# V product moved behind the turns of q and k, the feed-forward work spread over one more unit, and a new order of VectorE, ScalarE and GpSimd work in a six-layer local-attention stage

## What was changed

On TensorE the V product becomes a function of its own and goes from behind the q and k product to between the turns of q and k and the scores. The turn of the probabilities goes behind the scores. The feed-forward products move by one unit: variance to g = 1, up products 0 and 1 to g = 2, up product 2 to g = 3 (now in `p_v`), down to the end of g = 1. The loop over the scores has `par` innermost. On ScalarE the copy of V and the square of the first tile go behind the copies of qT and kT, and GELU goes from the end of g = 3 to the end of g = 0 of the next n. On VectorE the maxima and the differences go ahead of the norms, the three short steps of the inverse deviation go ahead of the rotation, and the residuals go to the end of a unit. GpSimd works with finer steps, and the gated product (`fh`) goes to g = 1.

```diff
@@
                         pe.wait_ge(sq_ok, (4 * n + g) * TILES)
                     if before and j == 1:
                         pe.wait_ge(rot_ok, (4 * n + g) * TILES)
+                    if j == 1 and has(n, g, 3):
+                        values_ready(n, g)
                     pe.matmul(p_qk[j][:], xs[:, j * 128:(j + 1) * 128], wqkv[:, bass.ds(base, QK)],
                               start=True, stop=True).then_inc(qk_mm, 1)
-                if has(n, g, 3):
-                    values_ready(n, g)
+
+            def project_v(n, g):
+                base = g * GC if whole(n) else ((n >> 3) & 1) * (GROUPS * GC) + g * GC
+                before = has(n, g, 1)
                 if before:
                     pe.wait_ge(v_ok, 4 * n + g)
-                    if g == 2 and live(n - 2):
+                    if g == 3 and live(n - 2):
                         pe.wait_ge(up_ok, FCH * (n - 2) + 1)
-                    if g == 1 and live(n - 3):
+                    if g == 0 and live(n - 3):
+                        pe.wait_ge(up_ok, FCH * (n - 2))
+                    if g == 2 and live(n - 3):
                         pe.wait_ge(ffn_ok, n - 2)
                 for j in range(TILES):
                     last = pe.matmul(p_v[:, j * VC:(j + 1) * VC], xs[:, j * 128:(j + 1) * 128],
@@
                     pe.wait_ge(x_ok, u - 2)
                 if g == 0 and live(n - 2):
                     pe.wait_ge(xc_ok, n - 1)
-                if g == 1 and live(n - 2):
+                if g == 2 and live(n - 2):
                     pe.wait_ge(var_ok, n - 1)
-                if g == 2 and live(n - 2):
+                if g == 3 and live(n - 2):
                     pe.wait_ge(up_ok, FCH * (n - 2) + 2)
-                if g == 3 and live(n - 2):
-                    pe.wait_ge(up_ok, FCH * (n - 2) + 3)
                 pe.wait_ge(qkn_ok, (u + 1) * TILES)
...
-                for par in range(2):
-                    rows = slice(64 * par, 64 * par + 64)
-                    for hp in range(2):
-                        for r in range(2):
-                            for q in range(4):
-                                col = (hp * 2 + r) * 2 * WIN
-                                t = (4 * (q // 2) + 2 * r + q % 2) * WIN
+                for hp in range(2):
+                    for r in range(2):
+                        col = (hp * 2 + r) * 2 * WIN
+                        for q in range(4):
+                            t = (4 * (q // 2) + 2 * r + q % 2) * WIN
+                            for par in range(2):
+                                rows = slice(64 * par, 64 * par + 64)
                                 last = pe.matmul(p_s[q * WIN:(q + 1) * WIN, par, col:col + 2 * WIN],
...
             def feed_forward(n, g):
-                if g == 0 and live(n - 2):
+                if g == 1 and live(n - 2):
                     pe.wait_ge(xq_ok, n - 1)
                     q_out(n, g)
                     pe.wait_ge(xc_ok, n - 1)
                     pe.matmul(p_a[:, 0:T], ones[:], xq[:], start=True, stop=True).then_inc(var_mm, 1)
-                if g == 1 and live(n - 2):
+                if g == 2 and live(n - 2):
                     pe.wait_ge(xn_ok, n - 1)
                     pe.wait_ge(in_w1, 32 * loads(n, 2))
                     v_out(n, g)
+                    if live(n - 3):
+                        pe.wait_ge(ffn_ok, n - 2)
                     up(n - 2, 0, p_v)
                     q_out(n, g)
-                    pe.wait_ge(var_ok, n - 1)
                     up(n - 2, 1, p_a)
-                if g == 2 and live(n - 2):
-                    q_out(n, g)
-                    pe.wait_ge(up_ok, FCH * (n - 2) + 2)
-                    up(n - 2, 2, p_a)
+                if g == 3 and live(n - 2):
+                    v_out(n, g)
+                    pe.wait_ge(up_ok, FCH * (n - 2) + 1)
+                    up(n - 2, 2, p_v)
...
 
             def mean(n, g):
                 if g == 3 and live(n - 1):
                     pe.wait_ge(xf_ok, n)
                     q_out(n, g)
                     if live(n - 2):
-                        pe.wait_ge(up_ok, FCH * (n - 1))
+                        pe.wait_ge(up_ok, FCH * (n - 2) + 2)
                     pe.matmul(p_a[:, 0:T], ones[:], xf[:], start=True, stop=True).then_inc(mu_mm, 1)
 
             def down(n, g):
-                if g == 0 and live(n - 3):
+                if g == 1 and live(n - 3):
                     pe.wait_ge(fh_ok, n - 2)
                     pe.wait_ge(in_w2, 32 * loads(n, 3))
                     v_out(n, g)
@@
...
                     values(n, g)
                 if has(n, g, 1):
                     turn(n, g)
+                if has(n, g, 0):
+                    project_v(n, g)
+                if has(n, g, 1):
+                    scores(n, g)
                 if has(n, g, 2):
                     turn_probs(n, g)
-                down(n, g)
-                if has(n, g, 1):
-                    scores(n, g)
                 mean(n, g)
                 if has(n, g, 3):
                     out_proj(n, g)
                 feed_forward(n, g)
+                down(n, g)
...
+            def squares_back(n, g):
+                act.wait_ge(rot_ok, (4 * n + g) * TILES + 1)
+                act.activation(sq[:, 0, :], p_qk[0][:], ACT.Square).then_inc(sq_ok, 1)
+
+            def values_in(n, g):
+                u = 4 * n + g
                 act.wait_ge(v_mm, u + 1)
                 if live(n - 1):
                     act.wait_ge(pv_mm, u - 3)
                 act.activation(vn[:, g, :, :].rearrange("p j c -> p (j c)"), p_v[:], ACT.Copy).then_inc(v_ok, 1)
-                act.wait_ge(rot_ok, u * TILES + 1)
-                act.activation(sq[:, 0, :], p_qk[0][:], ACT.Square).then_inc(sq_ok, 1)
...
+
+            def turned_k(n, g):
+                u = 4 * n + g - 1
                 act.wait_ge(kT_mm, u + 1)
                 act.activation(kT[:, :, WIN:WIN + T], p_b[:].rearrange("p (a t) -> p a t", a=2), ACT.Copy).then_inc(kT_ok, 1)
...
             def variance(n, g):
-                if g == 0 and live(n - 2):
+                if g == 1 and live(n - 2):
...
             def gelu(n, g):
-                if g == 3 and live(n - 2):
-                    act.wait_ge(up_ok, FCH * (n - 1))
+                if g == 0 and live(n - 3):
+                    act.wait_ge(up_ok, FCH * (n - 2))
...
@@
                     turned_out(n, g)
                 if has(n, g, 1):
                     turned(n, g)
+                if has(n, g, 1):
+                    turned_k(n, g)
+                if has(n, g, 0):
+                    squares_back(n, g)
                 feed_forward(n, g)
+                if has(n, g, 0):
+                    values_in(n, g)
                 normalised(n, g)
                 if has(n, g, 0):
                     inverse_norms(n, g)
+                up_out(n, g, 2, 0, p_v)
                 if has(n, g, 2):
                     turned_probs(n, g)
-                up_out(n, g, 1, 0, p_v)
                 if has(n, g, 1):
                     exps(n, g)
+                up_out(n, g, 3, 2, p_v)
+                gelu(n, g)
+                up_out(n, g, 2, 1, p_a)
                 variance(n, g)
-                up_out(n, g, 1, 1, p_a)
-                up_out(n, g, 2, 2, p_a)
-                gelu(n, g)
...
-            def rotate(n, g):
+            def rotate(n, g, j):
                 u = 4 * n + g
                 lay = layer(n) * (TILES * 256)
                 if has(n, g, 1):
...
+                    dve.wait_ge(qkn_ok, u * TILES - TILES + j + 1)
+                if j == 0:
+                    dve.wait_ge(qk_mm, u * TILES + 1)
+                else:
+                    dve.wait_ge(sq_ok, u * TILES + 1)
...
+                dve.tensor_tensor(c, q, table(0, 0, HD), ALU.mult)
+                dve.tensor_tensor(s[:, :, :, 0:32], q[:, :, :, 32:64], table(1, 0, 32), ALU.mult)
+                dve.tensor_tensor(s[:, :, :, 32:64], q[:, :, :, 0:32], table(1, 32, 64), ALU.mult).then_inc(rot_ok, 1)
+
...
+            def length(n, g, j):
+                u = 4 * n + g
+                if j == 1:
+                    if has(n, g, 1):
...
+                else:
+                    dve.wait_ge(sq_ok, u * TILES + 2)
+                    dve.tensor_reduce(ss[:, 0, :], sq[:, 0, :].rearrange("p (h d) -> p h d", d=HD), AX.X, ALU.add).then_inc(n_ch, 1)
+                    dve.wait_ge(n_ch, 3 * u + 1)
+                    dve.tensor_scalar(ss[:], ss[:], 1e-24, None, ALU.max).then_inc(ss_ok, 1)
+
+            def shift(n, g):
+                if g == 3 and live(n + 1):
+                    dve.wait_ge(v_mm, 4 * n + 4)
...
-            def softmax(n, g):
+            def maxima(n, g):
                 u = 4 * n + g - 1
                 dve.wait_ge(s_mm, u + 1)
                 s = p_s.rearrange("p a (q c) -> p a q c", c=2 * WIN)
                 dve.tensor_reduce(smax[:], s, AX.X, ALU.max).then_inc(mx_ch, 1)
...
+            def differences(n, g):
```

(89 more changed lines are left out.)

## The program it belongs to

```python
def shift_tokens(t):
    a, s = jnp.split(t, 2, -1)
    s = jnp.pad(s, ((0, 0), (1, 0), (0, 0)))[:, :-1]
    return jnp.concatenate([a, s], -1)
def attn_layer(x, Wqkv, qs, ksc, Wo):            # 16 heads of 64, windows of 32
    q, k, v = jnp.split(x @ Wqkv, 3, -1)         # each brought to (b, heads, n, 64)
    q = l2norm(q) * qs
    k = l2norm(k) * ksc
    q = q * cos * scale + rotate_half(q) * sin * scale
    k = k * cos * inv + rotate_half(k) * sin * inv
    out = local_attention(q, k, v)               # each window sees itself and the one before
    return out.transpose(0, 2, 1, 3).reshape(b, n, INNER) @ Wo
def ffn_layer(x, g, bln, W1, b1, W2, b2):
    mu = x.mean(-1, keepdims=True)
    var = ((x - mu) ** 2).mean(-1, keepdims=True)
    xn = (x - mu) / jnp.sqrt(var + 1e-05) * g + bln
    a, gate = jnp.split(xn @ W1 + b1, 2, -1)     # 341 wide each
    return a * jax.nn.gelu(gate, approximate=False) @ W2 + b2
for i in range(DEPTH):                           # DEPTH = 6
    x = attn_layer(shift_tokens(x), ...) + x
    x = ffn_layer(shift_tokens(x), ...) + x
```

## Baseline

| | before |
|---|---|
| median of 3 runs | 2502.23 us (2502.08 to 2505.84) |
| the profiled execution | 2505.53 us, span 2503.7 us |
| TensorE matmul busy | 2210.1 us, 88% |
| TensorE weight load busy | 1662.1 us, 66% |
| VectorE busy | 1925.7 us, 77% |
| ScalarE busy | 1474.2 us, 59% |
| GpSimd busy | 1285.1 us, 51% |

### Profiler output for the unedited kernel

The page is one execution under the profiler, slowest core; times in us unless marked ns, Lnnn a source line. Parts: engine busy times, 40 slices in busy tenths (PEclk is TensorE's granted clock), DMA queues, the critical chain, the costliest instruction groups (busy, mean ns, idle before and its releaser), DMA issues.

```text
span 2503.7 us, 100933 instructions
## 1 busy us (share of the span) xinstructions
PE 2210.1 (88%) x38761; PEld 1662.1 (66%) x38761; DVE 1925.7 (77%) x6272; ACT 1474.2 (59%) x3309; POOL 1285.1 (51%) x1346
## 2 busy tenths in 40 slices
PE   5888889886499999999999999999999999999995
PEld 3766677665266766766666666766766666666663
DVE  4666667655488888888888888888888888888882
ACT  1222222222267777777777777777777777777774
POOL 3000000000366666666666666666666666666661
PEclk9655555555699999999999999999999999999997
DMA  2000000000300001100011000100011000110000
GB/s 69 2 3 3 3 3 2 3 2 2 100 28 28 26 23 58 34 26 22 26 59 32 24 26 26 61 28 26 22 29 65 22 26 26 32 32 26 26 22 21
DMA packets 44965, 68.48 MB, mean 27 GB/s; under 512 B 14804, under 2 KB 22668, under 8 KB 43664
## 3 DMA queue, kind: packets, MB, share of 16 engines
q1 hardware_dynamic: 43648, 65.42, 8.5%
q10 hardware_dynamic: 1168, 1.06, 0.1%
HBM read 21.37 MB, written 1.05 MB: 9 GB/s over the span
## 4 chain that ended last, share of the span: by engine, by line
PE 32%; DVE 17%; ACT 12%; issue 11%; DVEq 1%; POOL 1%; ACTq 1%; SPq 0%; DMA 0%; POOLq 0%
PE p_qk L787 6%; PE p_b L895 4%; PE p_so L859 4%; PE p_so L881 4%; PE p_a L911 3%; PE p_v L798 3%; DVE t_smax L1162 3%; PE p_a L822 2%; ACT t_qT L1001 2%; DVE t_sinp L1138 2%; PE p_v L911 2%; DVE t_ssub L1166 2%; ACT L1071 2%; DVE t_nv L1191 2%; PE p_so L873 1%
## 5 line engine op out<-in xcount | busy, mean ns | idle before, releaser
L1257 POOL TENSOR_TENSOR t_cosp<-t_cosp,t_sinp 128x512 f32<-128x512 f32 x384 | 497.2, 1303 | 126.3 <-DVE t_sinp L1138 126.2
L1263 POOL TENSOR_TENSOR t_qkn<-t_cosp,t_rn 128x512 f32<-128x512 f32 x384 | 392.1, 1042 | 284.8 <-DVE t_rn L1156 284.8
L787 PE MATMUL p_qk<-t_wqkv,t_xs 128*128 (+1 forms) x768 | 365.8, 599 | 19.9 <-DMA t_wqkv<-in_wqkv 17.5
L538 POOL TENSOR_TENSOR hs<-h,halves 128x8 f32 (+1 forms) x256 | 53.5, 209 | 551.1 <-DVE h L434 551.1
L1135 DVE TENSOR_TENSOR t_cosp<-p_qk,t_tab 128x512 f32<-128x512 f32 x384 | 263.4, 686 | 93.6 <-ACT t_sq L979 61.1
L288 PEld LDWEIGHTS p_gates<-hp,whp 128*128 128x128 bf16 x6144 | 197.0, 105 | 161.5 <-DVE hp L432 122.4
L1286 POOL TENSOR_TENSOR t_prob<-t_prob,t_pinv 128x512 f32<-128x512 f32 x192 | 200.1, 1042 | 184.4 <-DVE t_pinv L1175 184.4
L288 PE MATMUL p_gates<-hp,whp 128*128 128x8 bf16 x6144 | 211.4, 169 | 94.2 <-DVE hp L432 82.4
L1010 ACT ACTIVATE t_prob<-t_ssub 128x512 f32<-128x512 f32 x192 | 121.0, 630 | 238.5 <-DVE t_ssub L1166 238.5
L787 PEld LDWEIGHTS p_qk<-t_wqkv,t_xs 128*128 128x128 f32 x768 | 146.9, 192 | 124.8 <-issue 110.5
L331 ACT ACTIVATE th<-p_gates 128x32 f32<-128x32 f32 x256 | 50.4, 197 | 297.4 <-PE p_gates L288 297.4
(11 more groups left out here) (176 smaller groups left out, 5202.7 us busy)
## 6 DMA issues: line engine op xcount, KB each, us to landing
t_vp<-t_vn SPq DMA_DIRECT2D x192, 192.0 KB, 2.4
t_wqkv<-in_wqkv SPq DMA_DIRECT2D x6, 1536.0 KB, 8.1
t_vp<-t_vn SPq DMA_DIRECT2D x192, 32.0 KB, 2.0
t_wo<-in_wo SPq DMA_DIRECT2D x6, 512.0 KB, 3.9
t_w<-in_w SPq DMA_DIRECT2D x6, 342.0 KB, 3.2
w<-in_e_w SPq DMA_DIRECT2D x2, 1024.0 KB
t_w<-in_w SPq DMA_DIRECT2D x6, 171.0 KB
xT<-in_xT SPq DMA_DIRECT2D x4, 256.0 KB, 5.6
```

What stands on the lines that cost most here:

```text
L787: pe.matmul(p_qk[j][:], xs[:, j * 128:(j + 1) * 128], wqkv[:, bass.ds(base, QK)], start=True, stop=True).then_inc(qk_mm, 1)
L1257: pool.tensor_tensor(cosp[:, j, :], cosp[:, j, :], sinp[:, j, :], ALU.add).then_inc(add_ok, 1)
L1263: pool.tensor_tensor(qkn[:, j, :].rearrange("p (h d) -> p h d", d=HD), cosp[:, j, :].rearrange("p (h d) -> p h d", d=HD), rn[:, j, :].unsq ...
```

## A guess before measuring

TensorE was taken as nearly the bound, 34.90 of 37.37 us busy per four units. 1.5 - 0.2 - 1.1 + 0.3 = 0.5 us per four units, 24 us in all, gave 2478 us, between 2442 and 2508 us.

## Timing with the edit

New time over old: 0.9852, so faster.

The changed kernel takes 2465.59 us (median of 4 runs, 2464.38 to 2466.67) against 2502.15 us before in the same session: the ratio is 0.9852, 95% interval 0.9837 to 0.9866. 36.6 us went.

What follows compares the result with a forecast made beforehand.

Steps and rivals of the forecast that it cites:

- The loop's order is neutral: In TensorE's score products: the new order of the score loop was taken as neutral, with no gain or loss.
- The clock stays at full: On TensorE: matmuls busy 34.90 of 37.37 us per four units at the full granted clock; no fall was forecast.
- The V product fills the gap ahead of the scores in three of four units: TensorE's wait for the qT and kT copies, about 0.5 us a unit, closes: 1.5 us less per four units.
- The new small waits: Small new waits in the three units that GELU doesn't disturb: some 0.2 us lost per four units.
- GELU gives part of it back: In the unit GELU disturbs, the scores wait for kT after V: about 2 us idle, 1.1 more than before.
- an earlier start of GELU: On ScalarE: GELU may start earlier in its unit, giving 0.3 us per four units.
- VectorE isn't the bound, so the order of its work matters little: VectorE needs 31.65 us per four units; maxima ahead of norms remove its wait for exponentials, but it isn't the bound.

## Afterwards

### Why the prediction came out right in its range, and where it was wrong

The prediction was 2478 us; 2465.59 us were measured, 36.6 us less than before where 24 us had been forecast. That it came as near as 12 us is in part luck. What it described is a new order with a loop over the scores that changes nothing; the changed kernel with the old loop put back took 2505.97 us, 28 us more than forecast, and the new loop, which the forecast had at nothing, takes 40 us off that.

**The main cause of the measured outcome** is two changes that work together: the new order of the products, with V in the gap ahead of the scores, and the new loop over the scores, which alternates between the two row halves of 64 rows each (`par`). The 36.6 us are 0.74 us in each of 48 times four units. With the loop alone put back, four units at the full clock take 36.9 us: the order is worth 0.47 us of the 0.74 (37.37 to 36.9 us), 23 us in all, and the loop 0.27 us (36.9 to 36.63 us), 13 us. The loop does a second thing: without it TensorE's granted clock falls in this order, and the order's gain is lost. The four combinations:

| | order before | new order |
|---|---|---|
| old score loop | 2502.15 us, four units 37.37 us | 2505.97 us, four units 36.9 us, in 17 of 43 cases 38.6 us |
| new score loop | 2497.42 us, four units 37.23 us | 2465.59 us, four units 36.63 us |

When the two mixed kernels were timed, the kernel before took 2503.1 us beside them. So the loop is worth 5.7 us in the order before and 40.4 us in the new one; the order costs 3 us with the old loop and gains 31.8 us with the new one.

**The loop's order is neutral**: wrong, and this is the step that failed. The 64 score products of a unit take 0.86 instead of 0.99 us. In the new order that makes four units 36.63 instead of 36.9 us, 13 us over 48; about half of the 0.52 us that the products save goes into a new wait, 0.33 us of the second q and k product for VectorE's differences. And with the old loop TensorE's granted clock fell from 1.00 to 0.50 for 3.4 us behind the idle time that GELU causes in 17 places, at 1.7 us each, 29 us; with the new loop it stayed at 1.00 from 705 to 2400 us of the profiled execution. Alternating the row halves is the shorter way in the traces, but they don't show the reason. With one row half after the other 64 loads of 106 ns and 64 products of 219 ns lie in 0.99 us, so loads overlap products there; with the halves alternating the means are 105 and 225 ns, in 0.86 us.

**The clock stays at full**: the prediction read 1.00 over four units of the kernel before and carried it over. This held in the changed kernel only because of the loop that it called neutral. Moving V, the turn of the probabilities and the down product in the kernel before, with the copies and the values' wait in the places that go with it, took 2516.81 us, slower than before by 0.56% (0.37 to 0.75%): the clock fell 16 times, although four undisturbed units were 0.3 us shorter. The old loop without GELU's table loads took 2396.81 us and kept the clock at 1.00 from 800 to 2300 us. So here the falls took both waits of TensorE and the work around them, and short waits were enough: 0.46 and 1.60 us in one unit with the old loop, 2.2 us with V moved alone.

**The V product fills the gap ahead of the scores in three of four units**: this was right. TensorE idled 0.35, 0.87 and 0.37 us there before, together 1.59 us (forecast 1.5), and not at all after. The new small waits, forecast at 0.2 us, stand in the fourth unit.

**GELU gives part of it back**: right in kind, too small in size. The prediction took an extra idle time of 1.1 us behind GELU less 0.3 us for an earlier start of GELU. GELU's first table load started later, not earlier: 1.89 us into its unit where it had been 1.11 us. With the old loop put back, where the work is the same as before, the unit behind GELU has about 2.1 us of idle time instead of 0.88, 1.2 us more. It is 1.60 us for the copy of kT (the forecast had 2) and 0.46 us of the turn for the normalised q and k, which the prediction didn't have. With the new loop the wait of 0.33 us for the differences comes on top, 2.39 us in all. That the order's 0.5 us in four units still came out (0.47 us) is in part because TensorE's busy time fell too, from 34.90 to about 34.8 us, which the prediction had at nothing. A square in place of GELU, without the two table loads, took 2389.48 us and removed the 1.60 us, 76 us in all.

**VectorE isn't the bound, so the order of its work matters little**: wrong. With the norms put back ahead of the maxima and differences the changed kernel took 2607.45 us, 142 us more. The differences free the banks for the values, and TensorE waited for them up to 1.8 us instead of 0.3 us, and the clock fell 34 times besides. With V moved in the kernel before, where the norms also come first, that wait was 0.2 us: the order of VectorE's work matters with the rest of the change, not by itself. What the new order of VectorE does in the kernel before was not run.

What stays open: why the changed kernel, with 2.39 us idle behind GELU, keeps the clock, and the one with the old loop, with about 2.1 us, loses it in 17 of 43 steady groups of four units. The runs show that it takes the idle time and the old loop together, not by what measure the chip decides. Why products that alternate between the row halves are shorter stays open too. Nor were the spreading of the feed-forward products and the finer steps of GpSimd run by themselves.

### What to carry to other kernels

When an order is changed to close idle time, list TensorE's idle time unit by unit, and compare kernels with the same work. Between the kernel before and the changed one the sum seems to stay (2.47 and 2.39 us), as if the order had brought nothing; with the new score loop in both it falls from 2.89 to 2.39 us. When two changes come together, run all four combinations: the loop was worth 6 us in one order and 40 us in the other. Try small products (here 64x64 on 64 rows by 32 columns) with the row halves alternating, which took 0.86 instead of 0.99 us a unit here. But where something else holds up the same work the gain becomes idle time, three quarters of it in the order before. And several short idle times gathered into one long one can cost the clock, as in 17 of 43 cases here: look at the granted clock of single units, as the mean of 0.98 from 705 to 2400 us (new order, old loop) hides units that are 1.7 us longer.

### What the runs showed of the hardware

- 64 products of 64x64 on tiles of 64 rows by 32 columns take 0.99 us with one row half after the other, and 0.86 us with the halves alternating.
- With the old score loop in the new order the granted clock fell from 1.00 to 0.50 for 3.4 us behind idle times of 0.46 and 1.60 us within one unit. The output product then took 1.92 instead of 1.03 us, and the unit grew from 11.6 to 13.2 us.
- The falls came in some repetitions and not in others of the same work, 17 of 43, and the 2.47 us of idle time of the kernel before, spread over four units, never brought one between 705 and 2400 us. Nor did 2.39 us in one unit with the new score loop.
